# One of nine deformable taps by matrix products over all source pixels, in an fp32 kernel on Trainium2

**Profiler page.** How to read it: one execution, slowest core, us unless ns; L and a number is a source line. 1 busy time by engine, 2 the same in 40 slices (tenths; PEclk the granted TensorE clock), 3 DMA queues, 4 the chain that set the end, 5 groups by cost and what they waited for, 6 DMA issues and landing times. The chain is left out here.

```text
span 3151.1 us, 31529 instructions
## 1 busy us (share of the span) xinstructions
PE 1530.3 (49%) x11604; PEld 869.1 (28%) x11604; DVE 1932.1 (61%) x1751; ACT 863.4 (27%) x1126; POOL 1716.7 (54%) x1350
## 2 busy tenths in 40 slices
PE   3665641223222322223222220054689899898997
PEld 2544420101000100001000000044255555555555
DVE  4222145555555555555455545467899999999995
ACT  2111151111111111111111110053645545455451
POOL 2000017777777777777777777705345454454542
PEclk9788865555555555555555555568799999999999
DMA  9999854655455455554455445222222232222321
GB/s 365 406 429 429 369 168 138 161 145 141 132 149 148 131 137 138 154 139 136 135 143 150 135 131 140 92 114 70 61 80 65 58 90 55 77 69 57 89 55 54
DMA packets 335014, 467.54 MB, mean 148 GB/s; under 512 B 185697, under 2 KB 276853, under 8 KB 318961
## 3 DMA queue, kind: packets, MB, share of 16 engines
q1 hardware_dynamic: 273936, 297.33, 28.0%
q0 software_dynamic: 61024, 169.50, 20.0%
HBM read 381.16 MB, written 85.45 MB: 148 GB/s over the span
## 5 line engine op out<-in xcount | busy, mean ns | idle before, releaser
L435 POOL DMA_INDIRECT gath<-table,idx x1152 | 1215.1, 1055 | 433.2 <-issue 372.0
L610 DVE TENSOR_TENSOR gath<-gath,p_stat 128x2304 f32<-128x2304 f32 x128 | 327.0, 2554 | 748.1 <-DMA gath<-table,idx 684.8
L647 PE MATMUL p_z<-wz,pairs 128*128 128x384 f32 x384 | 261.4, 811 | 452.2 <-issue 448.1
L493 ACT ACTIVATE zt<-p_z 128x384 f32<-128x384 f32 x192 | 93.4, 492 | 980.8 <-remote 598.2
L647 PEld LDWEIGHTS p_z<-wz,pairs 128*128 128x128 f32 x384 | 98.7, 296 | 603.7 <-issue 591.6
L637 PE MATMUL p_conv<-sides,wconv 128*128 128x512 f32 x64 | 66.3, 1139 | 398.2 <-issue 253.2
L1042 POOL TENSOR_TENSOR gated<-gated,outw_early 128x512 f32<-128x512 f32 x64 | 134.9, 2109 | 211.8 <-ACT gated L1104 211.8
L1276 PE MATMUL p_state<-xt,tri_early 128*128 128x512 f32 x512 | 235.3, 602 | 28.7 <-DVE prod L1159 28.7
L1159 DVE TENSOR_TENSOR prod<-p_state,query 128x2048 f32<-128x2048 f32 x80 | 182.1, 2276 | 59.4 <-PE p_state L1286 59.4
L655 PE MATMUL p_y<-ident,yt 128*128 128x128 f32 x64 | 17.8, 434 | 388.5 <-DVE yt L618 388.5
L289 PE MATMUL acc<-ring,win_a 128*32 128x128 f32 x3072 | 134.2, 341 | 146.2 <-DMA ring<-in_w 129.6
(11 more groups left out here) (243 smaller groups left out, 3014.4 us busy)
## 6 DMA issues: line engine op xcount, KB each, us to landing
ring<-in_w SPq DMA_DIRECT2D x64, 2304.0 KB, 19.4
table<-zt SPq DMA_DIRECT2D x256, 144.0 KB
table<-zt SPq DMA_DIRECT2D x512, 72.0 KB
hidw<-in_hidw SPq DMA_DIRECT2D x34, 1024.0 KB, 5.0
gath<-table,idx POOLq DMA_INDIRECT x1152
value<-in_inb_value POOLq DMA_DIRECT2D x16, 1024.0 KB, 7.9
xt<-in_x SPq DMA_DIRECT2D x4, 1024.0 KB, 8.0
resid<-xt SPq DMA_DIRECT2D x32, 128.0 KB, 2.4
```

The source lines that it names most:

```text
L435: nc.gpsimd.indirect_dma_start(out=gath[:, t % SLOTS, k].rearrange("p n c -> p (n c)"), out_offset=None, in_=tables[u], in_offset=bass.Ind ...
L610: tt(g, g, w, ALU.mult).then_inc(weighted, 1)
L647: nc.tensor.matmul(p_z[i % ZS][:], pairs[u][:, 4 * J:4 * J + 4].rearrange("p j w -> p (j w)"), wz[:, m * WIDE:(m + 1) * WIDE], start=True, ...
```

**Timings so far.**

| | before |
|---|---|
| time, median of 3 runs | 3042.29 us (3041.74 to 3077.03) |
| the profiled execution: span | 3151.1 us |
| GpSimd busy | 1716.7 us (54%) |
| VectorE busy | 1932.1 us (61%) |
| TensorE busy, matmuls | 1530.3 us (49%) |
| ScalarE busy | 863.4 us (27%) |
| DMA, mean over the span | 148 GB/s |

**Reference program.**

```python
def conv2d(x, w, b): ...          # 3x3, padding 1
offset = conv2d(x, offset_w, offset_b)                 # 18 channels
mask = 2.0 * jax.nn.sigmoid(conv2d(x, mod_w, mod_b))   # 9 channels
py = off[:, :, 0] + (ky + row - 1)
px = off[:, :, 1] + (kx + column - 1)
y0 = jnp.floor(py); x0 = jnp.floor(px)
wy = py - y0; wx = px - x0
...
corners = [(y0i, x0i, (1 - wy) * (1 - wx)), (y0i, x0i + 1, (1 - wy) * wx), (y0i + 1, x0i, wy * (1 - wx)), (y0i + 1, x0i + 1, wy * wx)]
for yy, xx, wt in corners:
    valid = (yy >= 0) & (yy < H) & (xx >= 0) & (xx < W)
    flat = jnp.clip(yy, 0, H - 1) * W + jnp.clip(xx, 0, W - 1)
    val = val + gather(xf, flat) * (wt * valid)[:, None]
val = val * mask[:, None]
return jnp.einsum('bckhw,ock->bohw', val, w.reshape(Co, -1, K))
```

**Patch.** The ninth tap (`DENSE = 1`) leaves the table, the gathers, the coordinates and the weights of the others (`FETCHED = 8`). For it, TensorE spreads the row and column positions and the gate over partitions (`spread_rows`, `spread_columns`), ScalarE makes hat functions max(0, 1 - |position - pixel|) of them (`row_hats`, `column_hats`) and VectorE multiplies row hat and gate (`gate_rows`). Then, for each of eight blocks of 128 source pixels, TensorE spreads the gated row hats over the block (`expand`), VectorE multiplies them by the column hats (`shares`), and TensorE multiplies the block's products in zt by this matrix and adds them up in p_y (`gather_share`), onto which `turn_result` accumulates the gathered taps. The PSUM buffers of p_z go from four to two; p_wide takes their place. VectorE does the shares between the steps of its gather blocks, `close` goes from the fourth block to the second, and `place` adds the base position ahead of the transpose. On TensorE `turn_result` of the batch before now comes ahead of `convolve`.

```diff
@@ -317,11 +319,14 @@
     SLOTS = NT
     LANE = 32
     CELLS = WP * WP
-    JS, CHUNKS, ZS, COPIES = 4, 3, 4, 12
+    JS, CHUNKS, ZS, COPIES = 4, 3, 2, 12
+    XY, BLOCKS, GS = 2 * FETCHED, 8, 2
+    ROWS = slice(0, 2 * DENSE * LANE)
+    SPREADS, TAKES, HATS, PRODUCTS = 1 + DENSE, 2 + DENSE, 1 + DENSE, BLOCKS * DENSE
     WIDE = TAPS * 2 * C // CHUNKS
     PIECES = RH * 3
     FIRST, PARTS = 2, 4
-    grid = [t[0:TAPS * CELLS].rearrange("(k y x) c -> k y x c", y=WP, x=WP) for t in tables]
+    grid = [t[0:FETCHED * CELLS].rearrange("(k y x) c -> k y x c", y=WP, x=WP) for t in tables]
     with ExitStack() as ctx:
         def sb(name, shape, dt=F32):
             return ctx.enter_context(nc.sbuf_tensor(name + "_1", shape, dt))
...
-        gath = sb("gath", [P, SLOTS, TAPS, 4, C])
+        gath = sb("gath", [P, SLOTS, FETCHED, 4, C])
...
+        share = [sb(f"share{n}", [P, 2, HALF]) for n in range(GS)]
         p_conv = pb("p_conv", [P, 2, HALF])
+        p_wide = pb("p_wide", [P, 2, HALF])
...
+        area = [p_wide, p_conv]
...
@@ -431,7 +444,7 @@
                     if not (known(b) and b == 0):
                         pool.wait_ge(summed, b * NT + (t + 1 - SLOTS))
                         pool.sem_inc(slot_free, 1)
-                    for k in range(TAPS):
+                    for k in range(FETCHED):
                         nc.gpsimd.indirect_dma_start(
                             out=gath[:, t % SLOTS, k].rearrange("p n c -> p (n c)"), out_offset=None, in_=tables[u],
                             in_offset=bass.IndirectOffsetOnAxis(ap=idx[u][:, t, k:k + 1], axis=0),
...
@@ -494,13 +507,36 @@
 
             def open_gates(b):
                 act.wait_ge(off_ready, b + 1)
-                nc.scalar.activation(gate[:], off[:, :, 18:27], ACT.Sigmoid).then_inc(gate_ready, 1)
+                nc.scalar.activation(gate[:], off[:, :, 18:18 + FETCHED], ACT.Sigmoid).then_inc(gate_ready, 1)
+
+            def row_hats(b):
+                act.wait_ge(spread_out, b * SPREADS + 1)
+                if not (known(b) and b == 0):
+                    act.wait_ge(rows_gated, b)
+                nc.scalar.activation(rowhat[ROWS], p_wide[ROWS, 0], ACT.Abs, bias=minus_place[ROWS]).then_inc(spread_taken, 1)
+                nc.scalar.activation(opening[ROWS], p_wide[ROWS, 1], ACT.Sigmoid).then_inc(spread_taken, 1)
+                act.wait_ge(spread_taken, b * TAKES + 1)
+                nc.scalar.activation(rowhat[ROWS], rowhat[ROWS], ACT.Relu, bias=1.0, scale=-1.0).then_inc(hat_ready, 1)
+
+            def column_hats(b, a):
+                act.wait_ge(spread_out, b * SPREADS + (a + 2))
+                if not (known(b) and b == 0):
+                    act.wait_ge(share_ready, b * PRODUCTS + (BLOCKS * (a + 1) - PRODUCTS))
+                nc.scalar.activation(colhat[a][:], area[a % 2][:], ACT.Abs, bias=minus_place[:]).then_inc(spread_taken, 1)
+                act.wait_ge(spread_taken, b * TAKES + (a + 3))
+                nc.scalar.activation(colhat[a][:], colhat[a][:], ACT.Relu, bias=1.0, scale=-1.0).then_inc(hat_ready, 1)
 
             def main(b, u, left):
+                row_hats(b)
                 if left:
                     pads(b + 1, 1 - u)
                     take_conv(b + 1)
+                column_hats(b, 0)
+                if left:
                     take_z(b + 1, 1 - u)
+                for a in range(1, DENSE):
+                    column_hats(b, a)
+                if left:
                     open_gates(b + 1)
 
             pads(0, 0)
...
@@ -553,19 +589,20 @@
                 input_stats(b - 1)
             link(input_stats(B - 1))
             start = link.n
-            PLACE, STEPS = 10, 13
+            PLACE, STEPS = 9, 12
             tt, ts = nc.vector.tensor_tensor, nc.vector.tensor_scalar
 
             def place(b, u):
                 step = Chain(dve, own_dve, b * STEPS + start)
                 dve.wait_ge(conv_taken, b * COPIES + COPIES)
-                step(tt(fold[:], parts[:, 0], parts[:, 1], ALU.add))
-                tt(fold[:], fold[:], parts[:, 2], ALU.add).then_inc(folded, 1)
+                step(tt(fold[u][:], parts[:, 0], parts[:, 1], ALU.add))
+                tt(fold[u][:], fold[u][:], parts[:, 2], ALU.add).then_inc(folded, 1)
                 dve.wait_ge(folded, b + 1)
-                nc.vector.transpose(off[:].rearrange("p t n -> p (t n)"), fold[:].rearrange("p t x -> p (t x)")).then_inc(off_ready, 1)
+                tt(fold[u][:], fold[u][:], base[:], ALU.add).then_inc(place_known, 1)
+                dve.wait_ge(place_known, b + 1)
+                nc.vector.transpose(off[:].rearrange("p t n -> p (t n)"), fold[u][:].rearrange("p t x -> p (t x)")).then_inc(off_ready, 1)
                 dve.wait_ge(off_ready, b + 1)
-                step(tt(pos[:], off[:, :, 0:18], base[:], ALU.add))
-                step(ts(pos[:], pos[:], -1.0, float(H), ALU.max, ALU.min))
+                step(ts(pos[:], off[:, :, 0:XY], -1.0, float(H), ALU.max, ALU.min))
                 step(nc.vector.tensor_copy(posi[:], pos[:]))
                 step(nc.vector.tensor_copy(low[:], posi[:]))
                 step(tt(over[:], low[:], pos[:], ALU.is_gt))
@@ -595,19 +632,42 @@
                 dve.wait_ge(y_added, b + 1)
                 nc.vector.bn_stats(row_stats[:, bass.ds(b, 1), :].rearrange("p o s -> p (o s)"), mine)
 
+            def gate_rows(b):
+                dve.wait_ge(spread_taken, b * TAKES + 2)
+                dve.wait_ge(hat_ready, b * HATS + 1)
+                if not (known(b) and b == 0):
+                    dve.wait_ge(rows_spread, b * PRODUCTS)
+                nc.vector.scalar_tensor_tensor(out=gated_rows[ROWS], in0=opening[ROWS], scalar=2.0, in1=rowhat[ROWS],
+                                               op0=ALU.mult, op1=ALU.mult).then_inc(rows_gated, 1)
+
+            def shares(b, some):
+                for n in some:
+                    a = n // BLOCKS
+                    if n % BLOCKS == 0:
+                        dve.wait_ge(hat_ready, b * HATS + (a + 2))
+                    dve.wait_ge(rows_spread, b * PRODUCTS + (n + 1))
+                    if not (known(b) and b == 0 and n < GS):
+                        dve.wait_ge(share_used, b * PRODUCTS + (n + 1 - GS))
+                    tt(share[n % GS][:], area[n % 2][:], colhat[a][:], ALU.mult).then_inc(share_ready, 1)
+
             def main(b, u, left):
                 weigh(b)
+                gate_rows(b)
+                done = 0
                 for t in range(NT):
-                    if t == 3:
-                        if not (known(b) and b == 0):
-                            close(b - 1)
-                        if left:
-                            place(b + 1, 1 - u)
-
-                    dve.wait_ge(gath_in[t % SLOTS], b * (16 * TAPS) + 16 * TAPS)
+                    if t == 1 and not (known(b) and b == 0):
+                        close(b - 1)
+                    if t == 3 and left:
+                        place(b + 1, 1 - u)
+                    upto = PRODUCTS * t // (NT - 1)
+                    half = (done + upto) // 2
+                    shares(b, range(done, half))
+                    dve.wait_ge(gath_in[t % SLOTS], b * (16 * FETCHED) + 16 * FETCHED)
                     g = gath[:, t % SLOTS].rearrange("p k n c -> p (k n) c")
-                    w = p_wts[:, t].rearrange("p (m o) -> p m o", o=1).to_broadcast([P, 4 * TAPS, C])
+                    w = p_wts[:, t].rearrange("p (m o) -> p m o", o=1).to_broadcast([P, 4 * FETCHED, C])
                     tt(g, g, w, ALU.mult).then_inc(weighted, 1)
+                    shares(b, range(half, upto))
+                    done = upto
                     dve.wait_ge(weighted, b * NT + (t + 1))
                     g = gath[:, t % SLOTS].rearrange("p k (s r) c -> p k s (r c)", s=2)
                     tt(g[:, :, 0], g[:, :, 0], g[:, :, 1], ALU.add).then_inc(halved, 1)
...
@@ -627,12 +687,14 @@
             pe.wait_ge(bn_in, 32)
             join_groups_tensor(nc, pe, bnmat[:], bn["mv"][:, 0, 0:1], 1, bn, gs, 2)
             join_groups_tensor(nc, pe, gnmat[:], gn["mv"][:, 0:FIRST, 0], FIRST, gn, gs, 3)
-            pe.wait_ge(consts_in, 80)
+            pe.wait_ge(consts_in, 112)
 
             def convolve(b, u):
                 pe.wait_ge(pad_ready, b * 8 + 8)
                 if not (known(b) and b == 0):
                     pe.wait_ge(conv_taken, b * COPIES)
+                    if not (known(b) and b == 1):
+                        pe.wait_ge(share_ready, b * PRODUCTS - PRODUCTS)
                 for q in range(2):
                     nc.tensor.matmul(p_conv[:, q], wconv[:, 0], sides[u][:, q].rearrange("p j w -> p (j w)"), start=True, stop=False)
                     part = slice(q * C, (q + 1) * C)
@@ -648,20 +710,82 @@
                                      wz[:, m * WIDE:(m + 1) * WIDE], start=True, stop=True).then_inc(z_done, 1)
 
             def turn_result(b, u):
-                if not (known(b) and b == 0):
```

(115 more changed lines are left out.)

**Predicted.** GpSimd's issue of gathers was taken as the bound: 179 us less, minus some 10 us for the shorter timed run and some 25 us for batch ends and fewer buffers, about 145 us gained; 2897 us predicted, range 2855 to 3120 us.

**Effect.** New time over old: 0.9419, so faster.

The kernel after took 2867.32 us (2865.66 to 2871.01), the kernel before beside it 3042.01 us (3040.30 to 3077.03): 174.7 us less, a ratio of 0.9419 with a 95% interval of 0.9366 to 0.9471. The profile of before that stands ahead of the prediction is of an execution of 3151.1 us, 109 us longer than its timed runs; a second profile of the same kernel, taken as the first experiment, spans 3037.7 us, and what follows compares with that one.

A forecast was written before the change was run, and what follows sets the result against it.

The forecast's parts named there:

- The cause of the gain: Deformable stage: GpSimd's issue of gathers is the bound; 8 gathers a batch fewer take 179 us off the path.
- The price of a gather: GpSimd in the deformable stage: a gather costs 1.40 us, so 8 x 1.40 x 16 = 179 us go.
- The ends of a batch: Turn of a batch: some 25 us lost to longer ends, the last share after the last gather, and two buffers, not four.
- the drawn-out profile: Whole kernel: some 10 us of the 179 us left off because the timed run is shorter than the profiled one.
- TensorE's work: TensorE, each batch: 64 us more for 32 fp32 products of 512 columns; in all 101 us at half clock, 51 at full.
- The 24 narrow ones: TensorE, each batch: the 24 narrow products of the change add some 12 us.
- The way to the other side: TensorE paces through 4.9 us hand-overs or half clock: batch 105 to 115 us, kernel about 3180 us; slower given 0.25.
- The granted clock: TensorE in the deformable stage: being busier, it is given more than 0.52 and stays under 90 us a batch.
- About 60 us a batch: VectorE in the deformable stage: a ninth less weighting plus eight products at 1.3 us, about 60 of 90 us, not the bound.

**Why the prediction was right, and where it was wrong in size.**

**The cause of the gain.** The forecast put the gain down to GpSimd's issue of gathers, which paces the deformable stage. That is what the runs show, and it is the main cause of the 174.7 us: 128 gathers fewer. With one gather of each block left out of the kernel before from the second batch on, 120 gathers, and nothing else changed, it took 150.2 us less; with 128 gathers put back into the changed kernel, into a tile that nobody reads, it took 3055.88 instead of 2867.32 us. A gather left out takes its bytes with it, and no run parted the two; but GpSimd waited for the landing of no gather, the DMA engines were busy 0.55 of the time in either kernel, and a gather landed later in the faster kernel (median 3.6 us from its issue, against 2.7 us).

A second profile of the kernel before, of an execution as long as the timed ones (3037.7 us), can be set beside that of the kernel after (2863.9 us). The stretch from the first to the last gather went from 1485.1 to 1312.3 us, which is 172.8 of the 173.8 us between the spans; what is ahead of it gave 1.9 us (457.7 to 455.8 us) and what is behind it took 0.9 us more (1094.9 to 1095.8 us). Of the 172.8 us, 128 x 1.290 = 165.1 us are the gathers no longer issued and 7.7 us a slightly faster pace of the others, fewer of which were held back by an addition of VectorE (last section).

**The price of a gather.** The forecast took 1.40 us, read from 400 us of an execution that was 109 us longer than the timed ones, and 179 us in all. In the second profile a gather costs 1.290 us, 165 us in all. Two numbers that stood side by side told of it: span 3151 us, timed 3042 us. The forecast saw the difference and took off 10 us for it; 14 us were due, 179 less 165.

**The ends of a batch.** This is the term that failed: some 25 us were left for longer ends of a batch, for the last share after the last gather, and for two p_z buffers instead of four. It measured below 1 us: from 520 to 1700 us GpSimd issued 915 of its 923 gathers after an idle gap of its own of 0.3 us at most, the last gather was followed by 1095.8 instead of 1094.9 us, and with two buffers ScalarE's evictions still came 0.65 to 0.85 us apart. GpSimd gathers a batch ahead of VectorE's need for the slots, so by the program what the other engines do at the turn of a batch reaches it only when they fall a whole batch behind. The gain was 174.7 us where about 145 were expected, and the forecast 30 us too high (2897 for 2867 us). These 25 us, subtracted in vain, are the largest part of it; the faster pace of the other gathers adds 8 us and the ends of the stretch 1 us, neither of which was foreseen, and 4 us too few were taken off for the drawn-out profile, which hid as much of the miss.

**TensorE's work.** The forecast asked 101 us a batch at half clock, from 64 us for 32 products of 512 columns. Measured, TensorE is busy 543.10 of 840 us, 53.1 us in a batch of 82.1 us, at a granted clock of 0.63; before it was 168.83 of 840 us, 18.7 us in a batch of 92.9 us, at 0.55, where the forecast had read 25 us from the drawn-out profile. The products were mis-sized twofold, because two of them run in about the time of one. TensorE's timeline of the changed kernel shows it, where the granted clock was 0.50:

```profile
1057.36 2.07 PE L699 MATMUL p_conv<-sides,wconv 128*128 128x512 f32 x2
...
1085.51 1.98 PE L768 MATMUL p_y<-share,zt 128*64 128x512 f32 x4 [4.11 <-DVE share L651]
1087.41 2.08 PE L759 MATMUL p_conv<-gated_rows,row_of 32*128 32x512 f32 x4
```

A full fp32 product of 512 columns is two records in 2.07 us. Two products into different 64 columns of the array are four records in 1.98 us, and two products from different 32 rows four records in 2.08 us. So the 32 products take 8 x (1.98 + 2.08) = 32 us at half clock, not 64. The 24 narrow ones, put at 12 us, took 6.4 us in that batch. By these terms all of TensorE's work at half clock is some 60 us a batch (an estimate), less than 82 us; no run held the clock down to test it. The Trainium skill, TensorEngine Tiling (Array Packing), Overview, describes the array as set up in independent tiles for small dimensions, with a speedup of "Up to 2×" where one is 64 or less. The trace agrees for pairs: 1.98 us for two products of 64 columns, 2.07 us for one of 128.

**The way to the other side.** The forecast's rival was that a hand-over from TensorE costs 4.9 us, or that the clock stays at one half, and a batch takes 105 to 115 us. The 4.9 us do not belong to the kernel: in the second profile of the same code, of 3037.7 us, ScalarE took p_z every 0.65 us. And doing the sixteen spreading products of a batch twice, some 10 us more work of TensorE in each batch, cost 10 us in the whole kernel (2877.23 us). The granted clock did rise, from 0.55 to 0.63; what a batch would take with it held at one half was not run.

**VectorE.** About 60 us a batch were forecast, shares at 1.3 us. Measured: shares at 1.21 us, and 578.28 of 840 us, 56.5 us of a batch of 82.1 us. Right, though the forecast left out that VectorE also stands about 20 us a batch ahead of its first share. Work and stop together are 77 us of 82.

**What to carry to other kernels.**

Before a price is read from a profile, set its span beside the timed median; where they differ by per cents, every hand-over and issue time in it is suspect, and one more profile settles it. Where one engine is occupied without a gap, count what it issues: each thing taken from it is worth its full price until the next engine's work *and* its in-order stops fill the batch, and here that is near (VectorE 77 of 82 us), so from these rows a second tap done this way could be expected to give less than the first; it was not run. To find whether a substitute costs anything, leave the original work out and put nothing in its place: that kernel is the floor to compare with. The substitute can still end below it, as here by 12 us, where it also changes what runs beside the pacing engine.

**What the runs showed of the hardware.**

The issue of a gather takes 0.946 us in the median, and 0.305 us pass on average until the next (350.7 us idle in 1151 gaps before, 309.2 us in 1015 after), together 1.251 us. The rest of the 1.28 to 1.31 us comes from those gathers that take longer. The traces give, for the gathers between 520 and 1720 us and, in the last column, for all:

| kernel | gathers | over 1.0 us | of these started while VectorE ran an operation with both operands in SBUF | time over 0.95 us, sum | the same over all gathers |
|---|---|---|---|---|---|
| before, second profile | 930 | 99 | 99 | 37.6 us | 45.7 us |
| before, 8 gathers a block | 929 | 107 | 107 | 37.9 us | 42.6 us |
| after | 937 | 44 | 44 | 27.4 us | 33.1 us |
| after, ninth gather back | 922 | 65 | 65 | 45.7 us | 62.7 us |
| after, spreading done twice | 932 | 61 | 61 | 35.8 us | 43.9 us |

The operation is nearly always the first addition of corners, from gath to gath. Timeline of the kernel before, second profile (start, duration):

```profile
1029.78 0.95 POOL L435 DMA_INDIRECT gath<-table,idx  x1 [0.30 <-issue]
...
1030.11 1.36 DVE L613 TENSOR_TENSOR gath<-gath 128x1152 f32<-128x1152 f32 x1
...
1031.03 1.26 POOL L435 DMA_INDIRECT gath<-table,idx  x1 [0.30 <-issue]
```

And of the kernel after, at two places:

```profile
1020.14 1.21 DVE L651 TENSOR_TENSOR share<-p_conv,colhat 128x1024 f32<-128x1024 f32 x1
1021.12 0.95 POOL L448 DMA_INDIRECT gath<-table,idx  x1 [0.30 <-issue]
1021.27 1.21 DVE L673 TENSOR_TENSOR gath<-gath 128x1024 f32<-128x1024 f32 x1
...
1022.37 0.95 POOL L448 DMA_INDIRECT gath<-table,idx  x1 [0.30 <-issue]
...
1204.73 1.20 DVE L673 TENSOR_TENSOR gath<-gath 128x1024 f32<-128x1024 f32 x1
1204.75 2.00 POOL L448 DMA_INDIRECT gath<-table,idx  x1 [0.30 <-issue]
```

A gather that starts inside the addition is held back until the addition has ended: the one at 1031.03 us ends at 1032.29 us, 0.82 us after the addition, and so does the one at 1204.75 us, at 1206.75 us. All 355 gathers over 1.0 us that started inside this addition, in the five traces of the table, end 0.81 to 0.83 us after it, whether that made them 1.0 or 2.1 us long. A gather that is already under way when the addition starts is not held back, and neither is one that starts in the last 0.13 us of it, as at 1022.37 us. A few that started up to 0.03 us after the addition did took their 0.95 us, and the addition took 0.05 us longer. Gathers that started while VectorE weighted a block, with the weights in PSUM, took 0.95 us on average, none over 1.0 us in any of the five traces. The Trainium skill, GPSIMD Engine Reference, Specifications, lists SBUF interfaces shared with VectorE, with contention for instructions "with two SBUF inputs"; the trace agrees with the kind of instruction. The Trainium skill, SBUF — State Buffer, "SBUF: two separate sides", says that whichever of the two starts first gets the shared port pair for the whole instruction, and the other blocks. The trace agrees where the addition came first, with the 355 gathers above. It differs where the gather came first: the addition at 1021.27 us, 0.15 us behind a gather's start, took its usual 1.21 us.

These held-back gathers account for what the number of gathers left over. The number of intervals times 1.251 us, plus the last column, gives the whole stretch of gathers to within 1 us in all five traces: 1151 x 1.251 + 45.7 = 1485.6 us before, measured 1485.1, and 1023 x 1.251 + 33.1 = 1312.9 us after, measured 1312.3. So at this bare price of 1.251 us, 160 us of the 172.8 us gained in the stretch are 128 issues, and 12.6 us are time for which gathers are no longer held back. The kernel after is held back 9.5 us less than the kernel before with 8 gathers a block (33.1 against 42.6 us), which is most of the 12 us by which it lies below the floor drawn from that one. With the ninth gather back it is held back 17 us more than the kernel before, and it took 16 us more. And spreading done twice made it 10.8 us more than in the kernel after, for 10 us in the kernel's time.

How much is held back depends on where gathers and additions meet. An addition over nine taps lasts 1.36 us, longer than the 1.25 us between two gathers, and 99 of 103 in the table's stretch held one back; over eight taps it lasts 1.21 us and can pass between two, and 40 of 116 held one back. While VectorE catches up after its stop, its round of a block in the kernel after is 6.24 us (additions at 1021.27 and 1027.51 us), five gathers of 1.25 us, so that gathers keep missing the addition. That width and phase decide it is read from the traces; no run changed either of them alone.
